# Flush units of 256 edges, and edge weights for couples of tiles on the two row halves of TensorE

### What is the reference?

```python
# L2: edge convolution, MUL = 128, HIDDEN = 64, eight edge features
h = edge_feats
for W in (W_mlp1, W_mlp2, W_mlp3):
    h = SILU_2MOM * silu(h @ W / sqrt(W.shape[0]))
w1, w2, w3, w4 = split(h @ W_mlp4 / sqrt(64), 4, axis=-1)    # 512 weights an edge
s0, s1 = x0[sender], x1[sender]                              # 128 and 128 x 3
p1 = w1 * s0 * y0
p2 = (w2 * s0)[:, :, None] * y1[:, None, :]
p3 = w3[:, :, None] * s1 * y0[:, None, :]
p4 = w4 * einsum("eum,em->eu", s1, y1) / SQRT3
msg0 = segment_sum(concat([p1, p4]), receiver)
msg1 = segment_sum(concat([p2, p3]), receiver)
# L3: softmax over the edges of a node, four heads of 256, two convolutions
e = exp(e - m[dst]); alpha = e / (s[dst] + 1e-16)
out = segment_sum(alpha[:, :, None] * h[src], dst)
```

### What does the change do?

Units become 256 edges (2 tiles): 64 full units and at most 8 more are 72 units, 144 tiles, 18 pairs. `h3` becomes two tensors, high and low parts, each with the even tiles of a pair on rows 0 to 63 and the odd tiles on rows 64 to 127, so that one third MLP layer serves all 8 tiles. The edge weights of two tiles are made together, in three passes (high x high, high x low, low x high), each for both tiles. There are four weight banks, four message buffers, one bank for the part `extra` of the scatter, and one MLP bank. `messages` is two instructions in place of three and runs two tiles ahead of `flush`, which comes after every second tile. The first MLP layer takes two matmuls on 32 rows in place of one on 64. In the fourth layer VectorE makes a diagonal matrix of the inverses, and the transpose becomes a matmul with it.

```diff
-NU = E // UNIT + NG
+FUNIT = 2 * P
+NF = E // FUNIT + NG
+NU = NF * FUNIT // UNIT
...
-            wmC = t2("wmC", [P, 2, P])
+            wmC = t2("wmC", [P, P])
-            h3 = t2("h3", [P, 2, 2, UNIT], F32R)
+            h3 = [t2(f"h3{part}", [P, 2, UNIT], F32R) for part in ("_hi", "_lo")]
-            msg = t2("msg", [P, 2, NBLK, MUL])
+            msg = t2("msg", [P, MSGB, NBLK, MUL])
-            STEPS, COPIES = 5, 7
-            STEP_AT = {0: 0, 1: 1, 3: 2, 4: 3, 6: 4}
+            STEPS, COPIES = 4, 5
+            STEP_AT = {0: 0, 1: 1, 2: 2, 4: 3}
...
                     def weights(p, b, i):
-                        u, k = divmod(i, UT)
+                        if i == 0:
+                            pe.wait_ge(s_h3, p + 1)
+                        if not isinstance(p, int) or p * PT + i >= 4:
+                            pe.wait_ge(s_msg, p * PT + i - 2)
+                        cols = slice(i // 2 * P, (i // 2 + 1) * P)
+                        pe.sem_inc(s_gate_pe, 1)
+                        for n, (e, w) in enumerate(SPLIT_PASSES):
+                            for lane in range(2):
+                                rows = slice(lane * HID, (lane + 1) * HID)
+                                mm = pe.matmul(ps[W_BANK + (i + lane) % 4][:, :], h3[e][rows, b, cols], wm4_s[w][rows, :],
+                                               start=(n == 0), stop=(n == len(SPLIT_PASSES) - 1))
+                        mm.then_inc(s_w, 2)
...
-                        for part in range(2):
-                            mm = pe.matmul(ps[4 + i % 2][:, :], h3[:, b, u, k * P:(k + 1) * P], wm4_s[part][:, :],
-                                           start=(part == 0), stop=(part == 1))
-                        mm.then_inc(s_w, 1)
...
                     def pair(p, turn, b, more=True):
-                        for i in range(PT):
-                            if i < PT - 1:
-                                weights(p, b, i + 1)
+                        for i in range(0, PT, 2):
+                            if i + 2 < PT:
+                                weights(p, b, i + 2)
                             elif more:
                                 weights(p + 1, 1 - b, 0)
-                            if more and i in STEP_AT:
-                                edge_mlp(p + 1, turn, 1 - b, STEP_AT[i])
-                            scatter(p, i)
+                            for j in (i, i + 1):
+                                if more and j in STEP_AT:
+                                    edge_mlp(p + 1, turn, 1 - b, STEP_AT[j])
+                                scatter(p, j)
...
                     def messages(p, turn, i):
-                        for part in range(2):
-                            ins = dve.tensor_tensor(out_[:, 2 + part * 3:5 + part * 3, :],
-                                                    w[:, None, (2 + part) * MUL:(3 + part) * MUL].to_broadcast([P, 3, MUL]),
-                                                    feat[:, MUL:].rearrange("p (m v) -> p m v", m=3), ALU.mult)
-                        ins.then_inc(s_msg, 1)
...
+                        dve.tensor_tensor(out_[:, 2:, :].rearrange("p (a m) v -> p a m v", a=2),
+                                          w[:, 2 * MUL:].rearrange("p (a v) -> p a v", a=2)[:, :, None, :].to_broadcast([P, 2, 3, MUL]),
+                                          feat[:, MUL:].rearrange("p (m v) -> p m v", m=3)[:, None, :, :].to_broadcast([P, 2, 3, MUL]),
+                                          ALU.mult).then_inc(s_msg, 1)
...
+                    def flush(unit, side):
                         base = dve.value_load(ubase[0:1, bass.ds(unit, 1)], min_val=0, max_val=(NG - 1) * ACC_W)
-                        dve.wait_ge(s_sc, unit * UT + UT + 2)
+                        dve.wait_ge(s_sc, unit * FT + FT + 2)
+                        t = acc[0:GW, bass.ds(base + 4 * MUL, MUL)]
+                        dve.tensor_tensor(t, ps[EXTRA_BANK][0:GW, 0:MUL], t, ALU.add).then_inc(s_flx, 1)
                         t = acc[:, bass.ds(base, 4 * MUL)]
-                        dve.tensor_tensor(t, ps[u][:, :], t, ALU.add)
-                        t = acc[0:GW, bass.ds(base + 4 * MUL, MUL)]
-                        dve.tensor_tensor(t, ps[2 + u][0:GW, 0:MUL], t, ALU.add).then_inc(s_fl, 1)
+                        dve.wait_ge(s_fl, unit + 2)
+                        dve.tensor_tensor(t, ps[side][:, :], t, ALU.add).then_inc(s_fl, 1)
...
                         for i in range(PT):
+                            unit = p * (PT // FT) + i // FT
+                            if i + 2 < PT:
+                                messages(p, p, i + 2)
+                            elif more:
+                                messages(p + 1, p + 1, i + 2 - PT)
+                            if i % FT == 1:
+                                flush(unit, i // FT % 2)
...
-                        mm = pe.transpose(ps[4 + c % 2][:, g * P:(g + 1) * P], pn3[:, c, g * P:(g + 1) * P], ident[:, :])
+                        mm = pe.matmul(ps[4 + c % 2][:, g * P:(g + 1) * P], pc3[:, c % 2, g * P:(g + 1) * P], rd3[:, c % 2, :],
+                                       start=True, stop=True)
...
-                    pool.tensor_scalar(pn3[:, c, :], pc3[:, c % 2, :], ri3[:, c:c + 1], 1.0, ALU.mult, ALU.mult)\
-                        .then_inc(q["n"], 1)
...
+                def normal(t, c):
+                    dve.wait_ge(q["c"], t * 4 + c + 3)
+                    dve.tensor_scalar(rd3[:, c % 2, :], ident[:, :], ri3[:, c:c + 1], None, ALU.mult).then_inc(q["n"], 1)
```

More of the change, by code:

```diff
@@ L31 @@
 NG = N // GW
-NU = E // UNIT + NG
+FUNIT = 2 * P
+NF = E // FUNIT + NG
+NU = NF * FUNIT // UNIT
 PAIRS = NU // 2
-assert NU == 2 * PAIRS
+assert NU == 2 * PAIRS and NF * FUNIT == NU * UNIT
 ACC_W = 640
@@ L100, in graph_kernel @@
         ln_r = sb("ln_r", [P, NB])
-        ubase = sb("ubase", [P, NU], I32)
+        ubase = sb("ubase", [P, NF], I32)
         s_stage = [sem(f"s_stage{b}") for b in range(2)]
@@ L189, in graph_kernel @@
             sc_i = t0("sc_i", [P, 2, NG], I32)
-            ub_f = t0("ub_f", [P, NU])
+            ub_f = t0("ub_f", [P, NF])
             ef_sb = t0("ef_sb", [P, ET, 8])
@@ L939, in graph_kernel @@
             EFR = 2 * (R_Y - R_EF)
-            EFP = 2 * EFR
             UT = UNIT // P
@@ L944, in graph_kernel @@
             OHB = 4
[L945 to L948, removed]
+            MSGB = 4
+            FT = FUNIT // P
+            MLP_BANK, EXTRA_BANK, W_BANK = 7, 2, 3
+            wmA = t2("wmA", [EFR, P])
+            wmA_s = [t2(f"wmA{part}", [EFR, P], F32R) for part in ("_hi", "_lo")]
             wmB = t2("wmB", [P, P])
-            wmC = t2("wmC", [P, 2, P])
+            wmC = t2("wmC", [P, P])
             wm4_sb = t2("wm4_sb", [P, 4 * MUL])
@@ L953, in graph_kernel @@
             wout = t2("wout", [P, 2, 2, MUL])
-            rb = t2("rb", [P, 2, 2, UT, REC])
-            ra = t2("ra", [P, 2, UT, 2, 2, R_Y - R_EF])
+            rb = t2("rb", [P, 2, PT, REC])
+            ra = t2("ra", [P, 2, PT, R_Y - R_EF])
             shared = t2("shared", [P, 9 * N])
-            efT = t2("efT", [EFP, UNIT], F32R)
+            efT = t2("efT", [EFR, UNIT], F32R)
             hA = t2("hA", [P, UNIT])
@@ L981, in graph_kernel @@
             s_mT2, s_mT2a, s_mT2v, s_o2 = (sem(n) for n in ("s_mT2", "s_mT2a", "s_mT2v", "s_o2"))
-            s_x2, s_x3in, s_wm, s_upd, s_upper, s_lows = (
-                sem(n) for n in ("s_x2", "s_x3in", "s_wm", "s_upd", "s_upper", "s_lows"))
+            s_x2, s_x3in, s_wm, s_upd, s_lows = (
+                sem(n) for n in ("s_x2", "s_x3in", "s_wm", "s_upd", "s_lows"))
             s_ln1a, s_ln1ar, s_ln1b, s_ln1br, s_ln2, s_ln2r = (
                 sem(n) for n in ("s_ln1a", "s_ln1ar", "s_ln1b", "s_ln1br", "s_ln2", "s_ln2r"))
-            s_w4, s_gate_pe, s_o2c = (sem(n) for n in ("s_w4", "s_gate_pe", "s_o2c"))
-            STEPS, COPIES = 5, 7
-            STEP_AT = {0: 0, 1: 1, 3: 2, 4: 3, 6: 4}
+            s_w4, s_gate_pe, s_o2c, s_flx = (sem(n) for n in ("s_w4", "s_gate_pe", "s_o2c", "s_flx"))
+            STEPS, COPIES = 4, 5
+            STEP_AT = {0: 0, 1: 1, 2: 2, 4: 3}
             with nc.Block() as block:
@@ L992, in _, with edges @@
                 def _(sp):
-                    def edges(u):
-                        return records.ap()[bass.ds(u * UNIT, UNIT), :].rearrange("(p t) k -> p t k", p=P)
+                    def edges(p, f):
+                        rows = records.ap()[bass.ds(p * (2 * UNIT) + f * FUNIT, FUNIT), :]
+                        return rows.rearrange("(p t) k -> p t k", p=P)
                     def load_input(p, b):
-                        for u in range(2):
-                            for copy in range(2):
-                                sp.dma_start(ra[:, b, :, copy, u, :], edges(p * 2 + u)[:, :, R_EF:R_Y]).then_inc(s_ra[b], 16)
+                        for f in range(PT // FT):
```

(134 more changed lines are left out.)

58 lines of the change are left out of this document (21 added, 37 removed).

### What does the profiler show before the change?

One profiled execution on the slowest core, in us unless ns is written; L12 is line 12 of the kernel. 1 busy time (PEld: TensorE's weight loads), 2 busy tenths in 40 slices (PEclk: granted clock), 3 DMA queues, 4 the chain that ended last, 5 costly groups with the idle time before them and its releaser, 6 DMA issues. The chain is left out here.

```text
span 1221.2 us, 23337 instructions
## 1 busy us (share of the span) xinstructions
PE 1122.3 (92%) x7269; PEld 783.2 (64%) x7301; DVE 699.0 (57%) x1843; ACT 501.0 (41%) x1253; POOL 507.4 (42%) x417
## 2 busy tenths in 40 slices
PE   4999978899999999995699999999999978899888
PEld 2444467687878878874566666666666654764573
DVE  8759889643151241424467666766666657723653
ACT  3000079522130231321466666666666424721560
POOL 5777774050722804501455555555645201300220
PEclk9999989899999999997799999999999989999999
DMA  7100000210210211101556566565565320000000
GB/s 269 43 10 9 9 10 4 104 70 1 103 69 10 94 69 40 63 0 19 150 145 171 157 157 170 141 150 142 141 156 107 68 70 1 1 1 0 1 1 35
DMA packets 86267, 90.34 MB, mean 74 GB/s; under 512 B 56465, under 2 KB 59601, under 8 KB 85970
## 3 DMA queue, kind: packets, MB, share of 16 engines
q0 software_dynamic: 16896, 43.53, 13.6%
q1 hardware_dynamic: 69330, 46.30, 13.1%
HBM read 84.17 MB, written 5.64 MB: 74 GB/s over the span
## 5 line engine op out<-in xcount | busy, mean ns | idle before, releaser
L1178 PEld LDWEIGHTS bank<-msg,ohy 128*64 128x64 f32 x1600 | 172.4, 138 | 82.7 <-issue 82.7
L1071 POOL DMA_INDIRECT shared<-xup_dram,rb x160 | 152.2, 952 | 161.3 <-DVE msg L1377 83.7
L1178 PE MATMUL bank<-msg,ohy 128*64 128x128 f32 x1600 | 211.2, 280 | 6.8 <-DVE msg L1377 6.8
L1181 PE MATMUL bank<-msg,ohy 128*64 128x128 f32 x1600 | 211.3, 280 | 0.0
L1181 PEld LDWEIGHTS bank<-msg,ohy 128*64 128x64 f32 x1600 | 172.4, 138 | 0.0
L1272 ACT ACTIVATE ohy<-oh,rb 128x64 f32<-128x64 f32 x640 | 162.7, 334 | 4.2 <-PE bank L1181 2.5
L1377 DVE TENSOR_TENSOR msg<-bank,shared 128x384 f32<-128x384 f32 x320 | 161.5, 545 | 0.0
L292 POOL DMA_INDIRECT records<-rec,pos_i x128 | 137.0, 1070 | 41.1 <-issue 40.1
L1374 DVE TENSOR_TENSOR msg<-bank,shared 128x256 f32<-128x256 f32 x160 | 67.2, 420 | 111.5 <-PE bank L1160 101.3
L334 PE MATMUL bank<-ohs,ohd 128*128 128x512 bf16 x480 | 110.7, 382 | 4.5 <-DVE ohs L527 2.8
L1570 POOL TENSOR_SCALAR pn<-pc,ri 128x512 f32<-128x512 f32 x32 | 34.4, 1076 | 187.5 <-DVE ri L1627 182.3
(11 more groups left out here) (277 smaller groups left out, 2283.2 us busy)
## 6 DMA issues: line engine op xcount, KB each, us to landing
w_sb<-in_L_gnn_W_dram SPq DMA_DIRECT2D x12, 512.0 KB
stage<-in_L_gnn_Wq_dram SPq DMA_DIRECT2D x4, 1024.0 KB, 5.2
stage<-in_L_gnn_Wk_dram SPq DMA_DIRECT2D x4, 1024.0 KB, 7.2
stage<-in_L_gnn_Wv_dram SPq DMA_DIRECT2D x4, 1024.0 KB, 5.1
stage<-in_L_gnn_Wskip_dram SPq DMA_DIRECT2D x4, 1024.0 KB, 5.0
stage<-in_L_gnn_Wlin_dram SPq DMA_DIRECT2D x4, 1024.0 KB, 5.2
ra<-records SPq DMA_DIRECT2D x80, 32.0 KB
shared<-xup_dram,rb POOLq DMA_INDIRECT x160, 3.5
```

The costliest lines, as they stand in the source:

```text
L1071: pool.indirect_dma_start(sg[:, i, :], None, xup_dram.ap()[:, :], bass.IndirectOffsetOnAxis(ap=rb[:, b, u, k, R_SRC:R_SRC + 1].bitcast(I32 ...
L1178: pe.matmul(bank[0:GW, col * MUL:(col + 1) * MUL], rows[:, y, :], m[:, blk, :], start=(k == 0 and n in (0, 4)), stop=(k == UT - 1 and n >= ...
L1181: mm = pe.matmul(bank[GW:P, col * MUL:(col + 1) * MUL], rows[:, y, :], m[:, blk, :], start=(k == 0 and n == 0), stop=(k == UT - 1 and n == ...
```

### What were the times without the change?

| | us |
|---|---|
| median of 3 runs | 1224.33 |
| profiled execution, its own time | 1222.91 |
| its span | 1221.2 |
| TensorE matmul busy | 1122.3 (92%) |
| TensorE weight load busy | 783.2 (64%) |
| VectorE busy | 699.0 (57%) |
| ScalarE busy | 501.0 (41%) |
| GpSimd busy | 507.4 (42%) |
| GpSimd `pn` in the chain that ended last | 2% of the span |

### Faster or slower?

Faster: a run takes 6.6% less time than it did.

The kernel after the change takes 1143.74 us (median of 4 runs, 1142.25 to 1144.61), the kernel before 1223.98 us (median of 4, 1222.17 to 1224.92): a ratio of 0.9345, 95% interval 0.9329 to 0.9361, or 80.2 us less.

What follows compares the result with a forecast made beforehand. TensorE was taken to pace the edge stage: 15.7 us a pair plus 0.5 for waits, times 18, is 292 us, saving 81; fourth layer 3 lost, setup 3 back. Predicted 1144 us, range 1124 to 1176.

Steps and rivals of the forecast that it cites:

- two terms that were too favourable in the edge stage: Edge stage on TensorE: MLP falling from 3.4 to 2.7 us a pair, and 0.5 us a pair for waits at couple borders.
- two that were too cautious outside it: Outside the edge stage: fourth layer taken as 3 us lost, shorter setup of MLP weights as 3 us given back.
- tiles fall away: Edge stage: units of 256 give 144 tiles in place of 160, 18 pairs.
- two tiles share their passes: Edge weights on TensorE: three overlapping passes at 0.22 us; with layout changes 0.98 us a couple in place of 1.54.
- a pair before is 18.7 us: Edge stage before, paced by TensorE: 187 matmul instructions a pair take 18.7 us, 20 pairs 373 us.
- a couple of tiles without MLP takes 3.26 us: Edge stage on TensorE after: a couple's scatter 2.28 us plus its edge weights with layout changes 0.98 us.
- one third MLP layer less saves 0.7 us: Edge MLP on TensorE: one layer less saves about 0.7 us a pair, leaving 2.7 of 3.4 us.
- 0.5 us a pair of waits at the couples' borders: Edge stage: 0.5 us a pair allowed for waits at couple borders, raising the pair from 15.7 to 16.2 us.
- VectorE comes close with the doubled flushes: Edge stage: flush every two tiles (about 0.8 us), messages and one-hots bring VectorE to 14.0 us a pair and waits.
- the fourth layer loses about 3 us: Fourth layer: 1.08 us of GpSimd traded for about 0.2 us of VectorE, 32 times; few us won to 6 lost.
- the shorter setup gives 3 us: Setup: the shorter setup of MLP weights gives 3 us back.

### Why the prediction came out right, and where its terms were wrong

The forecast was 1144 us in a range of 1124 to 1176, and 1143.74 us was measured. The mechanism of the edge stage was right: TensorE sets the pace, tiles fall away, and two tiles share their passes. That the total agrees within 0.3 us is luck: two terms that were too favourable in the edge stage were made up for by two that were too cautious outside it.

The main cause of the 80 us is the edge stage on TensorE, which fell by 67.1 us, in two nearly equal parts. First, fewer tiles: units of 256 edges leave 144 tiles in place of 160, and with units of 512 put back alone the edge stage took 32.7 us more and the kernel 1174.91 us, at an unchanged 17.02 us a pair. Second, a shorter pair, the other 34.4 us: 17.02 in place of 18.67 us, because the edge weights of two tiles run at the same time on the two halves of TensorE's rows. With both tiles on the same 64 rows (the odd tile's own weights left out), and with the same number and shape of instructions, a pair took 19.75 us, more than before the change, and the kernel 1186.25 us; two passes then lay 0.46 us apart in place of 0.23. The messages in two instructions and the deeper buffers were not tested alone.

- Forecast: a pair before is 18.7 us, 20 of them 373 us, paced by TensorE. The starts of the pairs are 18.67 us apart and the stage is 372.7 us.
- Forecast: a couple of tiles without MLP takes 3.26 us. Measured 3.23 us. The Trainium skill, "TensorEngine Tiling (Array Packing)", section "Key Properties", says that different tiles of the array can run their weight loads and matmuls in parallel; the 0.23 us of a pass on two halves, against 0.46 us on one, agree.
- Forecast: one third MLP layer less saves 0.7 us, so the MLP (the small network that makes the hidden values) costs 2.7 us a pair after 3.4. This term failed: after the change it took 3.5 us. By the distances between starts, beyond what the weights and scatters take without MLP, the transposes, the first layer, the second and each third layer cost 0.43, 0.42, 0.85 and 0.85 us before, 3.40 with two third layers; after they cost 0.54, 0.81, 1.06 and 1.06 us, 3.47. The layer saved was given back. The first layer is now two matmuls between two scatters, with changes of layout of its own, where it was one directly behind the edge weights. The second and third follow matmuls on 64 rows and use all 128: from the last pass of the weights at 723.46 to the second layer at 723.80 are 0.34 us, against 0.23 us before (704.69 to 704.92), and from that layer to the scatter 1.05 against 0.95 us, of which the step between the layer's own two instructions is 0.53 against 0.43 us. The Trainium skill, "TensorEngine Tiling (Array Packing)", section "Key Properties", says that a change of tiling mode drains TensorE, which would be a reason. The 0.53 us do not hang on the half of rows: with the third layer issued between two scatters, its two instructions were as far apart. No run here separates a drain from the load of the next weights.
- Forecast: 0.5 us a pair of waits at the couples' borders. Measured 0.6 us, but all of it once a pair for the low part of the hidden values, which GpSimd makes, and none for VectorE. With the third layer issued one tile earlier this wait fell from 9.0 to 1.8 us in 240, a pair took 16.53 us and the kernel 1134.30 us.
- So a pair was 17.02 us and not 16.2, and the stage 305.6 and not 292 us: 13.6 us less gained than forecast.
- Forecast: VectorE comes close with the doubled flushes (14.0 us a pair). It was busy 82.89 of 100 us, 14.1 us a pair, and does not bind: with half the flushes the pair stayed at 17.02 us, and with the earlier third layer TensorE was busy 100 of 100 us beside VectorE's 84.
- Forecast: the fourth layer loses about 3 us, since GpSimd's 1.08 us was off the busiest engine. This failed in sign: the layer took 6.8 us less, 6.2 of them in its two convolutions, and with GpSimd's pass put back alone the kernel took 1148.79 us, 5.1 us more, and the convolutions 5.6 us more. What counts is not how busy an engine is but whether the chain of waits runs through it: GpSimd stood between VectorE's inverse and TensorE's transpose with up to 1.73 us at a time, and it is 16.1% of that chain from 1020 to 1070 us. Over both convolutions TensorE's waits fell from 21.6 us for GpSimd to 2.5 us for the 0.29 us of VectorE that replaced it. The forecast also put at nothing that TensorE has 14.3 us more to do with the diagonal matrix (34.4 against 20.1 us); that work took up most of the wait that had gone.
- Forecast: the shorter setup gives 3 us. Measured: the first scatter starts 5.7 us earlier, but only 2.6 to 4.6 us earlier in five runs with the new setup, so 3 us is not refuted. The profile shows one part of it, GpSimd's wait for the MLP weights, 7.6 in place of 10.3 us; how the rest divides was not tested.

The two differences outside the edge stage, 9.8 and 2.7 us, nearly cancel its 13.6 us, and the second of them is within what executions differ by. (The forecast's terms add up to 1143 us; 1144 was stated.) An agreement within 0.3 us says nothing about the terms.

### What carries over to other kernels?

Two operands of 64 rows fill a matmul array only if they lie on different halves: put independent tiles there in pairs, and check that the passes start together. Price an operation between two array layouts by the distance from start to start with its neighbours, not by its own duration: one of the MLP's two third layers left here, 0.85 us of 3.4, and its time on TensorE rose to 3.5 us. And an engine with a small busy share can still be on the path; look for it in the chain of waits before calling its work free, and count what the replacement costs every other engine.

### What did the runs show of the hardware that was not expected?

Matmuls on separate halves of rows do not keep program order. With three passes of the even tile issued ahead of three of the odd one, the first and the fourth instruction started together (within 0.01 us), 0.34 us ahead of the second. The Trainium skill, "TensorE: Matmul & The Clock Gate", section "The mechanism", says that matmuls start and end in strict program order; the trace of that run differs in the starts, and the measurement decides. Whether the ends keep the order no trace here shows, since they are modelled.

GpSimd and VectorE slow each other. In the fourth layer before (timeline), the same GpSimd instruction, which divides the softmax (`pn`), takes 0.69 or 1.71 us, and VectorE's `pc` 0.69 or 1.10 us:

```profile
1049.58 0.69 POOL L1570 TENSOR_SCALAR pn<-pc,ri 128x512 f32<-128x512 f32 x1 [3.14 <-DVE ri L1627]
...
1051.02 0.69 DVE L1622 CUSTOM_DVE_ANT_0 pc<-e,count 128x512 f32<-128x512 f32 x1
...
1052.56 0.69 DVE L1595 TENSOR_TENSOR diag<-ident,sd 128x512 f32<-128x512 f32 x1
...
1052.62 1.71 POOL L1570 TENSOR_SCALAR pn<-pc,ri 128x512 f32<-128x512 f32 x1 [2.35 <-DVE ri L1627]
...
1053.77 1.10 DVE L1622 CUSTOM_DVE_ANT_0 pc<-e,count 128x512 f32<-128x512 f32 x1
```

The long `pn` starts 0.06 us after an instruction of VectorE, the short one while VectorE stands still. The long `pc` starts while the long `pn` runs, and ends after it. Over the two convolutions six of the 32 `pc` took 1.03 to 1.10 us before, none took over 0.70 us once GpSimd had no work there, and seven took 1.03 to 1.10 us with GpSimd's pass put back alone; their mean was 758, 686 and 771 ns. The Trainium skill, "SBUF — State Buffer", section "SBUF: two separate sides", says that the two engines share a pair of ports, which an instruction of GpSimd, or one of VectorE with two inputs in SBUF, holds for its whole length while the other is blocked; the lengthened pairs fit that. So the mean of 1.08 us for `pn` was no price of its own: 16 of its 32 executions took 0.69 to 0.70 us and the others 1.10 to 1.73 us.
